# Another order of the steps on all engines of a recurrent attention block, and two signals given in parts

## What was changed

Every engine's lists are permuted; the steps are the same ones. In the full pipeline, on TensorE `c_fv0` moves ahead of `b_score1`, `b_vtok` moves behind the two lora steps, `f_dec1` moves between the two `b_kv`, `b_acc` ahead of `f_m22`, `f_k3` ahead of all four `b_apply`, and `f_m23`, `f_m24`, `f_v2` and `f_v3` trade places around `b_gn` and `b_wo`. ScalarE does `b_rcopy` and `b_decays` around the gate's tanh, and `b_exp` behind the copy `f_k0`. Each quarter of the lora's mixed input is signalled by itself and waited for by itself, and the decay copy waits for its own input `dsh` rather than for the whole last decay step. Lists not shown below are permuted in the same manner.

```diff
 ORDER = dict(
     tensor=dict(
         first="""
-            warm6 f_norm f_lora1 f_lora0 f_pair1 f_m20 f_k0 f_k1 f_k2 f_k3 f_dec1 f_pair3 f_dec2 f_v0 f_v1 f_v2
+            f_norm warm6 f_lora1 f_lora0 f_pair1 f_m20 f_k0 f_k1 f_k2 f_k3 f_dec1 f_pair3 f_dec2 f_v0 f_v1 f_v2
...
         main="""
-            c_fk b_score0 c_fr0 b_score1 c_fv0 b_g0 b_score2 f_norm c_fr1 b_score3 b_g1 b_g2 b_score4 b_g3 c_fv1
-            b_ktok b_vtok f_lora0 f_lora1 f_m20 f_m21 b_kv0 b_kv1 f_dec1 f_dec2 f_m22 b_acc f_k0 f_k1 f_k2
-            b_apply0 f_k3 b_apply1 b_apply2 b_apply3 f_v0 f_m23 f_v1 f_m24 b_gn0 b_gn1 f_v2 b_wo0 b_wo1 f_r0
-            f_v3 b_norm20 b_norm21 f_r1 f_r2 f_r3""".split(),
+            c_fk b_score0 c_fr0 c_fv0 b_score1 b_g0 b_score2 f_norm c_fr1 b_score3 b_g1 b_g2 b_score4 b_g3 c_fv1
+            b_ktok f_lora0 f_lora1 b_vtok f_m20 f_m21 b_kv0 f_dec1 b_kv1 f_dec2 b_acc f_m22 f_k0 f_k1 f_k2 f_k3
+            b_apply0 b_apply1 b_apply2 b_apply3 f_v0 f_v1 f_m23 f_v2 b_gn0 b_gn1 f_m24 f_v3 b_wo0 b_wo1 f_r0
+            f_r1 b_norm20 b_norm21 f_r2 f_r3""".split(),
...
     vector=dict(
         first="""
-            f_xin f_mix1 f_mix2 f_mix0 f_centre n_stats f_centre0 n_norm""".split(),
+            f_xin f_centre f_mix1 f_mix2 f_mix0 n_stats n_norm f_centre0""".split(),
...
         main="""
-            b_step1 b_mul0 b_step2 b_mul1 b_red1 c_mul0 b_step4 b_mul2 b_red2 b_mul3 b_gate0 b_red3 b_mul4
-            b_step8 f_xin b_gate1 c_mul1 b_red4 f_mix0 b_kv b_scan b_exp n_stats b_var0 b_var1 b_root b_nrm0
+            b_step1 b_mul0 b_step2 c_mul0 b_mul1 b_step4 b_red1 b_mul2 b_red2 b_mul3 b_gate0 b_red3 b_mul4
+            b_step8 f_xin b_gate1 c_mul1 b_red4 f_mix0 n_stats b_kv b_scan b_exp b_var0 b_var1 b_root b_nrm0
             b_nrm1 b_gn b_wo0 b_wo1 b_xhat20 b_xhat21 n_norm b_norm2 b_xr""".split(),
...
     gpsimd=dict(
         first="""
-            f_mix3 n_stats f_mix4 f_sx""".split(),
+            n_stats f_mix3 f_sx f_mix4""".split(),
...
         main="""
-            b_prod0 b_prod1 b_prod2 b_prod3 b_prod4 c_out0 f_sx b_add1 c_out1 b_add2 b_add3 b_add4 b_s0 f_mix1
-            f_mix2 f_mix3 n_stats f_mix4 b_wo0 b_wo1""".split(),
+            b_prod0 b_prod1 b_prod2 b_prod3 b_add1 b_prod4 c_out0 f_sx c_out1 b_s0 b_add2 b_add3 b_add4 f_mix1
+            f_mix2 f_mix3 f_mix4 b_wo0 n_stats b_wo1""".split(),
...
     scalar=dict(
         first="""
-            f_norm f_lora0 f_lora1 f_k0 f_k1 f_dec1 f_mix3 f_v0 f_mix4 f_dec2 f_v1 f_r0 f_r1""".split(),
+            f_norm f_lora0 f_lora1 f_k0 f_k1 f_dec1 f_mix3 f_mix4 f_v0 f_dec2 f_v1 f_r0 f_r1""".split(),
...
         main="""
-            c_fk0 c_fk1 c_fr0 c_fr1 f_norm b_g0 b_g1 f_lora0 b_decays b_ktok f_lora1 b_vtok f_mix1 b_kv0 f_dec1
-            b_kv1 b_rcopy f_dec2 f_mix2 b_exp f_k0 b_sq0 b_sq1 f_mix3 f_k1 b_gn f_v0 f_mix4 f_v1 b_norm2 f_r0
+            c_fk0 c_fk1 c_fr0 c_fr1 f_norm b_rcopy b_g0 b_decays b_g1 b_ktok f_lora0 f_lora1 b_vtok f_mix1 b_kv0
+            f_dec1 b_kv1 f_dec2 f_mix2 f_k0 b_exp b_sq0 b_sq1 f_k1 f_mix3 b_gn f_v0 f_v1 f_mix4 b_norm2 f_r0
             f_r1""".split(),
...
         end="""
...
@@ -608,13 +608,10 @@
                 def run(b, par, n):
                     if i == (1 if first(b) else 0):
                         loaded("w1", 16 * NMIX)
-                        if not first(b):
-                            pe.wait_ge(s_["xin_ready"], b + C)
                     if not first(b):
                         pe.wait_ge(s_["g_ready"], 2 * b - 1 + i)
                     for q in range(C):
-                        if first(b):
-                            pe.wait_ge(s_["xin_ready"], q + 1)
+                        pe.wait_ge(s_["xin_ready"], C * b + q + 1)
...
@@ -1031,7 +1028,7 @@
 
             def b_decays(b, par, n):
 
-                act.wait_ge(s_["step_ready"], 4 * b + 4)
+                act.wait_ge(s_["dsh_ready"], b + 1)
...
@@ -1208,7 +1205,7 @@
                     ins = nc.vector.scalar_tensor_tensor(out=xmix[:, 2, c, :], in0=sx[:, c, :],
                                                          scalar=cols_s[:, c, MAA_X:MAA_X + 1],
                                                          in1=xnT[:, c, 1:L + 1], op0=ALU.mult, op1=ALU.add)
-                ins.then_inc(s_["xin_ready"], 1)
+                    ins.then_inc(s_["xin_ready"], 1)
...
@@ -1286,7 +1283,8 @@
                         dve.wait_ge(masks_ready, 4)
                     decay_keys(m).then_inc(s_["keys_ready"], 1)
                     w = totals(m).rearrange("p (c n two) -> p c n two", c=C, two=2)
-                    nc.vector.tensor_tensor(dsh[:, :, 1:NC], w[:, :, 0:NC - 1, 0], w[:, :, 0:NC - 1, 1], ALU.mult)
+                    nc.vector.tensor_tensor(dsh[:, :, 1:NC], w[:, :, 0:NC - 1, 0], w[:, :, 0:NC - 1, 1],
+                                            ALU.mult).then_inc(s_["dsh_ready"], 1)
```

More of the change, by code:

```diff
@@ L52 @@
         first="""
-            warm6 f_norm f_lora1 f_lora0 f_pair1 f_m20 f_k0 f_k1 f_k2 f_k3 f_dec1 f_pair3 f_dec2 f_v0 f_v1 f_v2
+            f_norm warm6 f_lora1 f_lora0 f_pair1 f_m20 f_k0 f_k1 f_k2 f_k3 f_dec1 f_pair3 f_dec2 f_v0 f_v1 f_v2
             f_v3 f_r0 f_r1 f_r2 f_r3""".split(),
         second="""
-            b_g0 f_norm b_score0 b_g1 b_g2 b_g3 b_score1 b_score2 b_score3 b_score4 b_vtok b_ktok f_lora0
-            f_lora1 b_kv0 f_m20 b_kv1 f_dec1 f_m21 b_acc f_m22 f_dec2 f_m23 b_apply0 b_apply1 f_k0 b_apply2
@@ L58 @@
-            b_apply3 f_k1 f_k2 f_v0 f_v1 b_gn0 b_gn1 f_k3 b_wo0 b_wo1 f_m24 f_v2 f_v3 f_r0 b_norm20 b_norm21
-            f_r1 f_r2 f_r3""".split(),
+            b_g0 b_score0 f_norm b_g1 b_score1 b_score2 b_g2 b_score3 b_score4 b_g3 b_vtok f_lora0 b_ktok b_kv0
+            b_kv1 f_m20 f_lora1 f_dec1 f_m21 f_m22 b_acc b_apply0 b_apply1 f_dec2 b_apply2 f_m23 b_apply3 f_k0
+            f_k1 f_k2 f_v0 f_v1 b_gn0 b_gn1 f_k3 b_wo0 b_wo1 f_m24 f_v2 f_v3 b_norm20 f_r0 f_r1 b_norm21 f_r2
+            f_r3""".split(),
@@ L65 @@
+            b_ktok f_lora0 f_lora1 b_vtok f_m20 f_m21 b_kv0 f_dec1 b_kv1 f_dec2 b_acc f_m22 f_k0 f_k1 f_k2 f_k3
+            b_apply0 b_apply1 b_apply2 b_apply3 f_v0 f_v1 f_m23 f_v2 b_gn0 b_gn1 f_m24 f_v3 b_wo0 b_wo1 f_r0
+            f_r1 b_norm20 b_norm21 f_r2 f_r3""".split(),
         end="""
-            c_fk b_score0 c_fr0 f_norm b_g0 b_score1 b_g1 c_fr1 b_score2 c_fv0 b_g2 b_score3 b_g3 c_fv1 b_score4
-            f_lora0 f_lora1 f_m20 b_vtok f_dec1 f_m21 b_ktok f_m22 b_kv0 f_dec2 b_kv1 b_acc f_k0 f_k1 f_m23 f_k2
@@ L68 @@
-            f_k3 b_apply0 b_apply1 b_apply2 b_apply3 f_v0 f_v1 f_v2 f_r0 b_gn0 b_gn1 f_m24 b_wo0 b_wo1 f_r1 f_v3
-            b_norm20 b_norm21 f_r2 f_r3""".split(),
+            c_fk b_score0 c_fr0 b_score1 f_norm c_fr1 b_score2 b_g0 b_g1 b_g2 b_score3 c_fv0 b_g3 c_fv1 f_lora0
+            b_score4 f_lora1 f_m20 b_vtok f_dec1 b_ktok f_m21 b_kv0 b_kv1 f_dec2 b_acc f_m22 f_k0 f_k1 b_apply0
+            f_k2 f_m23 b_apply1 b_apply2 b_apply3 f_v0 f_m24 f_v1 f_k3 f_r0 b_gn0 b_gn1 f_r1 b_wo0 b_wo1 f_v2
@@ L70 @@
+            f_v3 b_norm20 b_norm21 f_r2 f_r3""".split(),
         last="""
-            c_fk b_score0 c_fr0 b_score1 c_fr1 b_g0 b_score2 b_g1 b_g2 b_score3 b_g3 b_score4 b_vtok b_ktok
-            b_kv0 b_kv1 c_fv0 b_acc b_apply0 b_apply1 b_apply2 b_apply3 c_fv1 b_gn0 b_gn1 b_wo0 b_wo1 b_norm20
+            c_fk b_score0 c_fr0 b_score1 c_fr1 b_score2 b_g0 b_g1 b_score3 b_g2 b_g3 b_score4 b_vtok c_fv0
+            b_ktok b_kv0 b_kv1 b_acc c_fv1 b_apply0 b_apply1 b_apply2 b_apply3 b_gn0 b_gn1 b_wo0 b_wo1 b_norm20
@@ L75 @@
         first="""
-            f_xin f_mix1 f_mix2 f_mix0 f_centre n_stats f_centre0 n_norm""".split(),
+            f_xin f_centre f_mix1 f_mix2 f_mix0 n_stats n_norm f_centre0""".split(),
         second="""
-            b_prodx b_step1 b_mul0 b_gate0 b_step2 b_mul1 b_gate1 b_red1 b_step4 b_mul2 b_red2 b_mul3 b_red3
-            b_mul4 b_step8 f_xin b_red4 n_stats f_mix0 b_kv b_scan b_exp b_var0 b_var1 b_root b_nrm0 b_nrm1
-            n_norm b_gn b_wo0 b_wo1 b_xhat20 b_xhat21 b_norm2 b_xr""".split(),
+            b_prodx b_step1 b_mul0 b_step2 b_mul1 b_red1 b_step4 b_gate0 b_mul2 b_red2 b_mul3 b_red3 b_mul4
@@ L81 @@
+            b_step8 b_gate1 f_xin b_red4 f_mix0 b_kv b_scan b_exp b_var0 b_var1 b_root b_nrm0 b_nrm1 n_stats
+            b_gn b_wo0 b_wo1 b_xhat20 b_xhat21 b_norm2 n_norm b_xr""".split(),
         main="""
-            b_step1 b_mul0 b_step2 b_mul1 b_red1 c_mul0 b_step4 b_mul2 b_red2 b_mul3 b_gate0 b_red3 b_mul4
-            b_step8 f_xin b_gate1 c_mul1 b_red4 f_mix0 b_kv b_scan b_exp n_stats b_var0 b_var1 b_root b_nrm0
+            b_step1 b_mul0 b_step2 c_mul0 b_mul1 b_step4 b_red1 b_mul2 b_red2 b_mul3 b_gate0 b_red3 b_mul4
@@ L84 @@
+            b_step8 f_xin b_gate1 c_mul1 b_red4 f_mix0 n_stats b_kv b_scan b_exp b_var0 b_var1 b_root b_nrm0
             b_nrm1 b_gn b_wo0 b_wo1 b_xhat20 b_xhat21 n_norm b_norm2 b_xr""".split(),
         end="""
```

(44 more changed lines are left out.)

## The program it belongs to

```python
xn = ln(x);  sx = token_shift(xn, state[:, 1])            # previous token minus this one
xxx = tanh((xn + sx * maa_x) @ maa_w1)                    # "lora", five mixes of rank 32
x5 = xn + sx * (maa_stack + xxx @ maa_w2)                 # five mixed inputs
w = exp(-exp(time_decay + tanh(x5[1] @ decay_w1) @ decay_w2))
r, k, v, g = x5[3] @ Wr.T, x5[0] @ Wk.T, x5[2] @ Wv.T, silu(x5[4] @ Wg.T)
for t in tokens:                                          # per head, a 16x16 state
    out[t] = r_t @ (u * k_t v_t + s);  s = k_t v_t + w_t * s
x = x + (groupnorm(out) * g) @ Wo.T
xn2 = ln(x);  sx2 = token_shift(xn2, state[:, 0])
rr = sigmoid((xn2 + sx2 * maa_r) @ ffn_Wr.T)
kk = relu((xn2 + sx2 * maa_k) @ ffn_Wk.T) ** 2
x = x + rr * (kk @ ffn_Wv.T)
```

## Where the time went without the edit

| | value |
|---|---|
| median of 3 runs | 791.6 us (788.88 to 797.34) |
| profiled execution, its own time | 794.18 us |
| its span in the trace | 792.3 us |
| TensorE busy | 708.4 us (89%), 7260 matmuls |
| VectorE busy | 505.9 us (64%) |
| GpSimd busy | 385.0 us (49%) |
| ScalarE busy | 326.3 us (41%) |
| chain that ended last | TensorE 77%, VectorE 10%, ScalarE 7%, issue 4%, DMA 1% |
| mean granted TensorE clock | 0.937 |

### One profiled run, no edit

The page is one execution under the profiler, slowest core; times in us unless marked ns, Lnnn a source line. Parts: engine busy times, 40 slices in busy tenths (PEclk is TensorE's granted clock), DMA queues, the critical chain, the costliest instruction groups (busy, mean ns, idle before and its releaser), DMA issues.

```text
span 792.3 us, 17248 instructions
## 1 busy us (share of the span) xinstructions
PE 708.4 (89%) x7260; PEld 489.7 (62%) x7260; DVE 505.9 (64%) x771; ACT 326.3 (41%) x639; POOL 385.0 (49%) x223
## 2 busy tenths in 40 slices
PE   5994889998899899998899988998999989997677
PEld 3781677666574675656666666756767467664343
DVE  2868855585557765685665855577655847669641
ACT  2150754239422472417532394325634067415411
POOL 1057345665447455464455655475455645373010
PEclk9896889998999999999999999999999979998989
DMA  6900000001000200002000010002000020000000
GB/s 205 379 1 27 9 2 0 2 28 62 2 1 1 88 3 1 2 1 88 2 1 1 23 65 2 0 2 88 2 1 1 1 61 2 26 1 2 3 26 26
DMA packets 13131, 24.57 MB, mean 31 GB/s; under 512 B 3841, under 2 KB 5633, under 8 KB 12033
## 3 DMA queue, kind: packets, MB, share of 16 engines
q1 hardware_dynamic: 13056, 23.47, 8.6%
HBM read 18.35 MB, written 4.19 MB: 28 GB/s over the span
## 4 chain that ended last, share of the span: by engine, by line
PE 77%; DVE 10%; ACT 7%; issue 4%; DMA 1%; POOL 1%; POOLq 0%; ACTq 0%; SPq 0%; DVEq 0%
PE FB L578 27%; PE FA L859 7%; PE BAB L841 7%; PE FB L586 7%; PE FA L882 6%; PE BAB L754 4%; PE BAB L784 3%; PE BAB L818 3%; PE BAB L569 2%; PE FA L659 2%; ACT wide L1020 2%; DVE grs L1428 2%; PE FB L697 1%; ACT wT L967 1%; PE BAB L561 1%
## 5 line engine op out<-in xcount | busy, mean ns | idle before, releaser
L455 POOL TENSOR_TENSOR mixes<-mixes 128x1024 f32<-128x1024 f32 x30 | 77.6, 2585 | 164.8 <-ACT mixes L994 164.8
L493 POOL TENSOR_TENSOR pp<-rT,kT 128x2048 f32<-128x2048 f32 (+1 forms) x32 | 109.0, 3416 | 59.3 <-DVE rT L1259 59.3
L457 POOL TENSOR_TENSOR mixes<-mixes,xnT 128x1024 f32<-128x1024 f32 x30 | 75.7, 2524 | 2.4
L578 PE MATMUL FB<-mixes,wk_s 128*128 128x256 f32 x256 | 63.7, 405 | 3.6 <-ACT wT L967 3.6
L578 PE MATMUL FB<-mixes,wv_s 128*128 128x256 f32 x256 | 65.2, 405 | 0.0
L1353 DVE TENSOR_REDUCE half<-half 128x256 f32<-128x2048 f32 (+2 forms) x32 | 64.5, 2016 | 0.5
L1337 DVE TENSOR_TENSOR half<-BAB,vp 128x2048 f32<-128x2048 f32 x24 | 55.0, 2292 | 14.6 <-PE BAB L754 14.0
L859 PE MATMUL FA<-wide,fk_s 128*128 128x256 f32 x256 | 59.4, 392 | 1.9 <-DVE wide L1517 1.8
L578 PE MATMUL FB<-mixes,wg_s 128*128 128x256 f32 x256 | 60.8, 385 | 0.0
L578 PEld LDWEIGHTS FB<-mixes,wg_s 128*128 128x128 f32 x256 | 47.3, 190 | 20.8 <-issue 15.3
L578 PEld LDWEIGHTS FB<-mixes,wk_s 128*128 128x128 f32 x256 | 50.3, 202 | 13.0 <-issue 5.5
(11 more groups left out here) (159 smaller groups left out, 1322.2 us busy)
## 6 DMA issues: line engine op xcount, KB each, us to landing
pp<-x SPq DMA_DIRECT2D x8, 512.0 KB, 4.3
xt<-x SPq DMA_DIRECT2D x8, 512.0 KB, 3.8
out<-wide SPq DMA_DIRECT2D x7, 512.0 KB, 2.8
half<-wv SPq DMA_DIRECT2D x1, 1024.0 KB, 5.1
wk_s<-wk SPq DMA_DIRECT2D x1, 1024.0 KB, 7.8
wr_s<-wr SPq DMA_DIRECT2D x1, 1024.0 KB, 9.0
wg_s<-wg SPq DMA_DIRECT2D x1, 1024.0 KB, 11.0
wo_s<-wo SPq DMA_DIRECT2D x1, 1024.0 KB, 14.0
```

The costliest lines, as they stand in the source:

```text
L455: nc.gpsimd.tensor_tensor(slot, slot, sx, ALU.mult).then_inc(s_["mixm_ready"], 1)
L457: nc.gpsimd.tensor_tensor(slot, slot, xnT[:, :, 1:L + 1], ALU.add).then_inc(s_["mix_ready"], 1)
L493: ins = nc.gpsimd.tensor_tensor(pp[:, i % 2, 0:size].rearrange("p (n i j) -> p n i j", i=m, j=m), spread(r.unsqueeze(3), 3, m), spread(k.u ...
L578: ins = nc.tensor.matmul(dst[:, c * L:(c + 1) * L], weight[:, q, c * P:(c + 1) * P], src[:, q, :], start=(q == 0), stop=(q == C - 1))
```

## A guess before measuring

The prediction took TensorE to bound the kernel in the full pipeline. Its terms summed to 2.6 us for each of five sequences, 13 us, with filling and emptying about even, giving 780 us, range 768 to 794.

## Measured

The kernel now needs 2.5% less time.

The kernel took 771.61 us (median of 4 runs, 769.82 to 774.79), before the change 792.71 us (median of 4 runs, 788.88 to 797.34). The ratio is 0.9748, with a 95% interval of 0.9705 to 0.9792: faster by 2.5%, 21 us between the medians. The profiled execution took 769.82 us, with a span of 768.0 us: it is the fastest of its four, and the one profiled before the change (794.18 us) is slower than its median, so the two traces lie 24.3 us apart, 3 us more than the medians.

What follows compares the result with a forecast made beforehand.

Steps and rivals of the forecast that it cites:

- four terms: Savings per full-pipeline sequence: 0.5 us at `thR`, 0.9 us at the group norm, 0.5 us before the keys, 0.7 us from the clock.
- The term for the group norm: Group-norm transposes waiting for `b_nrm0`: `f_v2` ahead of them covers 0.9 us more than `f_m24`, so 0.9 of 2.0 us goes.
- The term for the clock: Matmuls right behind long TensorE waits: shorter waits restore about half of one slow stretch, 0.7 us per sequence.
- The 0.5 us for the crossed copy `thR`: At `f_m21`: `b_vtok` fills about 1 us of the 2.1 us wait, most returns ahead of `b_kv0`; 0.5 us net.
- The 0.5 us for the keys: Before the key projections: `f_dec1` and `b_acc` moved forward hide most of the 0.6 us wait, saving 0.5 us.
- The gap in the applies: Wait without a releaser inside `b_apply`, 8.6 us in 5, once per sequence: it stays, as the four stand in one run.
- Filling was even: Filling and emptying of the pipeline taken as even, perhaps 1 us lost to the stricter places.
- The way to be slower that was named: `b_exp` behind `f_k0` meets four unbroken `b_apply`: TensorE waits 3 to 4 us each, clock drops, about 803 us; chance 0.11.

## Looking back

### Why the prediction was right, and where its sum was off

The forecast was 780 us, with 768 to 794 as the range, and faster; measured were 771.6 us. The side and the place (the full pipeline) were right. The sum was too small: 13 us for the five full steps, where the trace shows 17.2 us, and nothing for filling and emptying, where the trace shows 7 us in the last three stretches. That it came within 9 us is partly luck: two of its four terms were not there, and made up for part of the two that were too small.

The main cause of the gain is the new order around the group norm in the full pipeline. With that order alone undone, the kernel took 783.3 us, 11.7 us over the changed kernel's 771.6 (ratios to the kernel before 0.9925 and 0.9748), and its full steps two to five took 92.1 us, as before the change (92.2 us; changed kernel 88.5 us). The order takes away a wait of 1.98 us in each of four full steps. Compared at the same granted clock a step is 1.8 to 2.3 us shorter by it; the rest of the 3.6 us is that more steps of the changed kernel ran above 0.96. Nearly 8 us more lie between the kernel with that order undone and the kernel before (783.3 us beside 791.1), in filling, the first full step and the end, and were not taken apart.

**The term for the group norm was mis-sized, as its cause was misread.** The prediction took the wait of 2.0 us as a chain that is 2 us longer than TensorE's work beside it, and counted 0.9 us for 0.9 us more of work. In truth 2.1 us of that chain were one VectorE instruction of 128x64 elements that took 2.36 us in place of 0.23, since GpSimd had started 0.06 us earlier on a multiply. The new order starts that multiply after the root, and the whole 1.98 us went. With GpSimd held back by a wait in the kernel before, the instruction took 0.23 us each time and TensorE's wait for the norm went too, which shows that GpSimd was the cause. That kernel as a whole was not faster (791.1 us beside 790.4), since other waits came for the one that went. The listed total (10.1 us in 5) also hid that it was four full steps and one other wait of 2.2 us in the last sequence.

**The term for the clock was right in kind and too small.** The prediction counted 0.7 us for each step, as half of one slow stretch of matmuls. The matmuls of full steps two to five took 86.3 us on average before and 84.4 us after, 1.9 us less, with a granted clock of 0.96 before and 0.96 to 1.00 after. A full step at 1.00 took 87.0 us and one at 0.96 took 90.3 us in the same execution, so the level of the clock is worth 3.3 us for each step. Not every step of the changed kernel got it back: its other waits of 1.84 us are still there.

**The 0.5 us for the crossed copy `thR` were not there.** The prediction had `b_vtok` fill part of TensorE's wait for that copy. The wait of 2.1 us turned into one of 1.84 us for VectorE's mix, which needs the matmuls just ahead. With `b_vtok` put back where it was the kernel took 772.6 us, no slower than can be told from 771.6.

**The 0.5 us for the keys were not seen either.** The waits of the key projections for the decay's exponential went, but shorter ones ahead of `b_acc` and inside `b_apply` came. Full steps two to five of the kernel with the old order around the norm and all other moves took 92.1 us, with the old lists 92.2 us.

**The gap in the applies stayed, as predicted**: 9.1 us in 8 after, 8.6 us in 5 before. But it did not return once per sequence, as the prediction read it: before the change only two of the five full steps had it (1.8 and 2.4 us), and after it four (5.4 us in all). The full step of the kernel before with the gap of 2.4 us and no wait for the norm was the longest of the five, 93.2 us.

**Filling was even, as predicted; the end was not.** The stretch of the `end` list fell from 91.8 to 87.4 us between the two traces, at a clock of 0.94 and 1.00, and the last two by 1.2 us each. With the lists for filling and emptying alone changed, the kernel took 789.1 us beside 790.2, within the noise, and with the full pipeline's lists alone 774.1 us beside 790.2. So the full pipeline's lists carry most of it. In both of these traces the `end` stretch ran at a clock of 1.00 and took 87.3 and 88.0 us, with the new and with the old list, so most of what it gained goes with the clock. One move of the last list cost time: with `c_fv1` and its multiply `c_mul1` put back behind the applies and the norm, the kernel took 766.4 us, and the wait of 5.8 us for the last group norm fell to 1.0 us. These 5 us are likely and not settled, as the two kernels ran beside different runs of the kernel before.

**The way to be slower that was named did not come, another nearly did.** The prediction feared that the copy `b_exp` on ScalarE (it expands the states for the applies; the prediction calls it exponential) and the four applies would meet at 3 to 4 us each. TensorE waited for it by 0.3 us in three steps, and in a fourth 1.7 us for VectorE's half of the same expansion. But with TensorE's new list and the old lists of the other engines the kernel took 802.0 us beside 791.1: each step waited 2.1 us for the second key copy, which ScalarE had behind a mix. The change moves that copy too. The sum of the prediction had looked at TensorE's list and had not asked which of its new places another engine's list must make possible.

The two signals in parts, which the prediction had not counted, do nothing that can be measured: alone they gave 788.5 us beside 790.2 (ratio 0.9988, 0.9954 to 1.0021).

### What to carry to other kernels

Before a wait is sized as "this chain against that cover", look at every instruction of the chain for one that is far longer than its like, and at what GpSimd does in that moment. Such a meeting can go when either side moves by a microsecond or two: here the root was through 1.4 us before GpSimd's multiply. Once off the root it fell on the gate product here, so choose where it falls: onto an instruction with cover, as this change did (the gate product, 4.0 us in place of 1.7, with waits of 0.8 us in all behind it), and not onto the next one that TensorE waits for, as adding a wait to the old order did (8.7 us in place of 1.7, and waits of 12.1 us). Compare steps at the same granted clock before a difference between them is put down to a wait. A reordering of one engine's list alone can be slower than none, so a new order is worked out for all engines together and its parts are not expected to add up.

### What the hardware showed that I had not expected

A VectorE instruction of 128x64 elements with both inputs in SBUF took 2.31 to 2.36 us in place of 0.23 when it started just behind a GpSimd multiply of 2.34 us, and one with an input in PSUM took its usual time beside GpSimd. Where VectorE's expansion of 128x1024 elements ran beside GpSimd, both slowed: in the kernel before, the VectorE instruction took 3.85 us (median) and 1.92 us where GpSimd was idle, and GpSimd's adds took up to 3.67 us in place of 2.18.

TensorE's clock differed between equal steps of one execution: with waits of 1.76 to 1.84 us ahead of the same matmuls in each of the five, it was granted 0.96 of the full speed on average in two steps, 0.98 in two and 1.00 in one. Its two levels are 2.4 and 1.2 GHz. The same value projection took 1.89 us in one place, where 1.00 of the full speed was granted, and 3.33 us right behind a wait of 1.98 us, where 0.56 was granted on average. The Trainium skill, page "TensorE: Matmul & The Clock Gate", section "Part 1: The HAM clock gate (the "warmup" mystery)", names these same two levels; the trace agrees, as the two times and granted shares show.
